# A graph network of five layers: register-table entries of 20 words instead of 17, and one-hots of the third stage made by VectorE

## The diff under test

An entry of the table becomes 20 words long; the registers loaded from it stay 16 or 17. In the third stage the one-hots move from ACT to DVE: in every second pair DVE compares the lane numbers with the local node numbers of four tiles in one instruction, and ACT's three instructions per pair go. The semaphore for the one-hots counts groups of four tiles, and its starting value goes.

```diff
-ENTRY = BODY + 1
+ENTRY = BODY + 4
...
-            sp.sem_inc(hot[2], PAIRS)
...
-                dve.load([node_reg], tbrow[32 * k:32 * k + 1, TURNS * ENTRY + BODY:(TURNS + 1) * ENTRY])
+                dve.load([node_reg], tbrow[32 * k:32 * k + 1, TURNS * ENTRY + BODY:TURNS * ENTRY + BODY + 1])
...
-            def locate(c, i):
+            def hot_quad(c, i):
 
                 par, h = i * CH // U, i * CH % U
+                dve.wait_ge(rec_in[i], c * PER[2] + (BEFORE[2] + PER[2]))
                 if h == 0:
-                    dve.wait_ge(rec_in[i], c * PER[2] + (BEFORE[2] + PER[2]))
                     dve.wait_ge(rec_in[i + 1], c * PER[2] + (BEFORE[2] + PER[2]))
-                    dve.wait_ge(hot[2], c * PAIRS + (U // 2 * (par + 1)))
                     dst_of = rec[:, par * U * RW:(par + 1) * U * RW].bitcast(F32).rearrange("p (t w) -> p t w", w=RW)[:, :, 2]
-                    V.tensor_tensor(local[:, par, :], node0[:, bass.ds(c * BODY + par * U, U)], dst_of, ALU.subtract)\
+                    V.tensor_tensor(local[:, par, :], dst_of, node0[:, bass.ds(c * BODY + par * U, U)], ALU.subtract)\
                         .then_inc(located, 1)
+                    dve.wait_ge(located, c * 2 + (par + 1 + TURNS * 2))
+                V.tensor_tensor(onehot[:, h:h + CH, :], lane[:, :].unsqueeze(1).broadcast_to([P, CH, P]),
+                                local[:, par, h:h + CH].unsqueeze(2).broadcast_to([P, CH, P]), ALU.is_equal)\
+                    .then_inc(hot[2], 1)
...
                     if p % 2 == 0:
-                        locate(c, p // 2)
+                        hot_quad(c, p // 2)
...
-            def hot_pair(c, p):
-
-                h = 2 * p % U
-                act.wait_ge(located, c * 2 + (p // (U // 2) + 1 + TURNS * 2))
-                act.wait_ge(done[2], c * BODY + (2 * p + BODY - U + 2))
-                for t in range(2):
-                    A.activation(onehot[:, h + t, :], lane[:, :], ACT.Abs, bias=local[:, 2 * p // U, h + t:h + t + 1])\
-                        .then_inc(apart, 1)
-                act.wait_ge(apart, c * BODY + (2 * p + 2))
-                A.activation(onehot[:, h:h + 2, :], onehot[:, h:h + 2, :], ACT.Relu, scale=-1.0, bias=ones[:, 0:1])\
-                    .then_inc(hot[2], 1)
...
                     hidden(c, p)
                     gate_of(c, p)
-                    hot_pair(c, p)
...
-                pe.wait_ge(hot[2], c * PAIRS + (p + 1 + PAIRS))
+                pe.wait_ge(hot[2], c * RING + (p // 2 + 1))
```

More of the change, by code:

```diff
@@ L210, in program @@
         located = sem("located")
-        apart = sem("apart")
         ones_in = sem("ones_in")
```

## What the kernel has to compute

```python
edge_index = jnp.stack([src, dst])
x = _layernorm(x + _L0_gnn_ref(x, edge_weight1, L0_gnn_weight, L0_gnn_gate_weight, src, dst, edge_type_16), axis=-1)
x = _layernorm(x + _L1_gnn_ref(x, edge_index, L1_gnn_W, L1_gnn_b), axis=-1)
x = _layernorm(x + _L2_gnn_ref(x, edge_index, edge_attr_64, L2_gnn_W1, L2_gnn_b1, L2_gnn_W2, L2_gnn_b2, L2_gnn_Wg, L2_gnn_bg, L2_gnn_gamma, L2_gnn_beta), axis=-1)
x = _layernorm(x + _L3_gnn_ref(x, edge_index, L3_gnn_W0, L3_gnn_b0, L3_gnn_g0, L3_gnn_beta0, L3_gnn_W1, L3_gnn_b1, L3_gnn_g1, L3_gnn_beta1), axis=-1)

# the third, _L2_gnn_ref, for every edge, summed by destination
ei = jnp.concatenate([x[src], edge_attr], axis=-1)
core = jnp.maximum(ei @ W1 + b1, 0.0) @ W2 + b2
gate = jax.nn.sigmoid(ei @ Wg + bg)
msg = gate * core
agg = jax.ops.segment_sum(msg, dst, num_segments=x.shape[0])
```

## The kernel as it stood

| what | value |
|---|---|
| median time of 3 runs | 7898.25 us (7897.76 to 7906.45) |
| the profiled execution: its time, its span | 7922.67 us, 7920.9 us |
| busy: PE, DVE, ACT, POOL | 5270.3, 4214.5, 2184.2, 5008.0 us |
| chain of waits, share of line 757 (DVEq, the register load) | 10% |
| third stage, 4400 to 5700 us: PE, DVE, ACT, POOL busy | 1166.09, 847.24, 713.35, 586.87 of 1300 us |
| fourth stage, 5700 to 6800 us: PE, DVE, ACT, POOL busy | 689.94, 628.43, 192.93, 786.88 of 1100 us |
| third stage, 4000 to 5500 us: DVE X (L835) waits for POOL rstd (L482) | 206.2 us in 40 waits |
| third stage, 4000 to 5500 us: DVE attr (L975) waits for ACT attr (L1225) | 42.7 us in 39 waits |

### Profiler output for the unedited kernel

The page is one execution under the profiler, slowest core; times in us unless marked ns, Lnnn a source line. Parts: engine busy times, 40 slices in busy tenths (PEclk is TensorE's granted clock), DMA queues, the critical chain, the costliest instruction groups (busy, mean ns, idle before and its releaser), DMA issues.

```text
span 7920.9 us, 128626 instructions
## 1 busy us (share of the span) xinstructions
PE 5270.3 (67%) x22602; PEld 3729.4 (47%) x22602; DVE 4214.5 (53%) x11705; ACT 2184.2 (28%) x4501; POOL 5008.0 (63%) x5181
## 2 busy tenths in 40 slices
PE   6999356565000566667999999999766666566565
PEld 3444233333000334335888888888534343333343
DVE  7700366565000455555666666666555555566665
ACT  3445011111000000002655555555311111133332
POOL 0477677776777777775444444444577777677775
PEclk9999677777555787888999999999877777676776
DMA  6454344444000344445554545555433334433434
GB/s 175 140 155 151 77 110 109 110 110 95 4 3 3 103 116 115 116 117 116 138 131 127 128 125 130 130 129 130 104 108 107 109 108 107 95 111 111 113 110 92
DMA packets 806730, 865.05 MB, mean 109 GB/s; under 512 B 582365, under 2 KB 627251, under 8 KB 794021
## 3 DMA queue, kind: packets, MB, share of 16 engines
q0 software_dynamic: 251904, 656.71, 31.8%
q1 hardware_dynamic: 498374, 60.19, 5.3%
q10 hardware_dynamic: 56412, 147.72, 5.0%
HBM read 713.27 MB, written 148.72 MB: 109 GB/s over the span
## 4 chain that ended last, share of the span: by engine, by line
PE 31%; issue 17%; POOL 14%; DVEq 13%; DMA 11%; DVE 11%; SPq 2%; ACT 1%; POOLq 0%; ACTq 0%
PE ps L1369 17%; POOL r_src L428 11%; DVEq L757 10%; PE ps L1451 4%; DVE acc L790 3%; PE ps L1462 3%; DMA arena<-t_rel,rec 2%; DMA arena<-t_h,rec 2%; POOL arena L452 2%; DMA arena<-t_x,rec 2%; DMA rec<-r_dst 2%; DVE onehot L783 2%; DMA arena<-t_y,rec 2%; PE ps L1387 2%; DVE acc L1010 1%
## 5 line engine op out<-in xcount | busy, mean ns | idle before, releaser
L1369 PE MATMUL ps<-arena,onehot 128*128 128x256 f32 (+1 forms) x4992 | 1886.4, 508 | 1866.9 <-DVE onehot L783 865.7
L1369 PEld LDWEIGHTS ps<-arena,onehot 128*128 128x128 f32 x4992 | 1094.9, 245 | 2579.0 <-issue 1795.3
L790 DVE TENSOR_TENSOR acc<-acc,ps 128x256 f32 (+1 forms) x3328 | 1396.8, 420 | 1035.7 <-PE ps L1369 977.5
L452 POOL DMA_INDIRECT arena<-t_pg,rec x832 | 803.1, 965 | 1080.4 <-DMA rec<-r_dst 489.1
L783 DVE TENSOR_SCALAR onehot<-lane,rec 128x128 f32<-128x128 f32 x2496 | 719.6, 301 | 1187.0 <-DMA rec<-r_src 612.0
L428 POOL DMA_INDIRECT r_src<-scat x800 | 949.9, 1187 | 515.6 <-issue 509.5
L452 POOL DMA_INDIRECT arena<-t_y,rec x832 | 792.9, 953 | 351.1 <-issue 179.9
L452 POOL DMA_INDIRECT arena<-t_rel,rec x832 | 791.8, 952 | 320.8 <-issue 189.6
L452 POOL DMA_INDIRECT arena<-t_x,rec x832 | 792.4, 952 | 294.5 <-issue 168.1
L452 POOL DMA_INDIRECT arena<-t_h,rec x832 | 792.1, 952 | 289.5 <-issue 202.8
L1369 PE MATMUL ps<-arena,early 128*128 128x256 f32 x1664 | 622.7, 505 | 512.9 <-DVE early L780 259.6
(11 more groups left out here) (185 smaller groups left out, 8673.1 us busy)
## 6 DMA issues: line engine op xcount, KB each, us to landing
t_rel<-arena ACTq DMA_DIRECT2D x98, 1024.0 KB, 4.1
rec<-r_dst SPq DMA_DIRECT2D x1664, 3.0 KB
early<-in_edge_attr SPq DMA_DIRECT2D x832, 32.0 KB
arena<-t_rel,rec POOLq DMA_INDIRECT x832
arena<-t_h,rec POOLq DMA_INDIRECT x832
arena<-t_pg,rec POOLq DMA_INDIRECT x832
arena<-t_x,rec POOLq DMA_INDIRECT x832
arena<-t_y,rec POOLq DMA_INDIRECT x832
```

The lines of the kernel that those rows point to most:

```text
L452: pool.indirect_dma_start(out=G[:, s, 0:width], out_offset=None, in_=table, in_offset=bass.IndirectOffsetOnAxis(ap=r[:, column:column + 1] ...
L790: V.tensor_tensor(a, a, bank[:, 0:width], ALU.add).then_inc(done[L], 1)
L1369: T_.matmul(ps[j % 4][:, 0:width], rows_of, G[:, j % U, 0:width], start=True, stop=True).then_inc(summed[L], 1)
```

## Expected

GpSimd's gathers were taken to set the pace outside the third stage, at least 20.0 us a turn. A gain of 145 us there and about zero in the third, taken as 133 us, gave 7765 us, between 7690 and 7840 us.

## On the chip

New time over old: 0.978, so faster.

The changed kernel takes 7726.8 us (7720.2 to 7729.3) against 7898.7 us before: ratio 0.978, 95% interval 0.976 to 0.980, or 172 us less. Its profiled execution has a span of 7727.6 us; that of the kernel before took 24 us more than its median, so differences of the two traces come out somewhat large (193 us).

The account below looks back on a forecast made before the run.

Parts of the forecast that it names:

- Where an entry starts sets the load's length: VectorE's register load opening each turn: 3.83 us in three turns of four, 1.35 us in the fourth; 20-word entries make all short.
- A load gives back only part of its 2.48 us where the gathers pace the loop: Four stages outside the third: each long load returns 0.72 us, in the last stage 1.55 us; 145 us in all.
- The third stage at zero: Third stage: 97 - 106 + 50 us, of which PE, busy 90% there, lets little through; about zero gain.
- what the loads give: Third stage: 39 long loads made short give back up to 39 x 2.48 = 97 us.
- what the comparisons cost: Third stage: DVE's four comparisons per turn cost 141 us; one falls into the wait for GpSimd's rstd, leaving about 106 us.
- what VectorE gets back when ScalarE no longer makes one-hots: Third stage: ACT loses three instructions per pair, and with them most of DVE's wait, about 1 us a turn or 50 us.
- three comparisons a turn on the path: Third stage: of DVE's four comparisons a turn, 0.68 us each, one falls into the rstd wait; the rest cost about 106 us.
- The strongest way to a slower end: Load length doesn't hang on the entry's start, so all comparisons are paid, nothing returns: about 8040 us; slower given 0.04.
- turns with a short load that borrow time from their long neighbours: Short-load turns may borrow from long neighbours, so the sum of -145 us was taken as 133 us.

## Looking back

### Why the prediction was right, and which term was mis-sized

The kernel became faster because VectorE's register loads became short. With the table's entries of 20 words alone the kernel took 7729 us, with both parts of the change 7727 us, and with the one-hots' move alone 7943 us, 42 us more than the 7901 us of the kernel before, run beside it.

**Where an entry starts sets the load's length: right.** The prediction read from the trace that with 17 words every fourth load took 1.35 us and the others 3.83 us, and took the start on a multiple of four words as the reason. The trace of the kernel before bears the reading out over all 260 loads: in each stage one short load is followed by three long ones, from the first turn on, 195 long in all. With 20 words the median of 260 loads is 1.345 us, the most 1.78 us. With the same 20 words, each entry written and read one word later, the least is 3.60 us and the kernel took 8031 us. The Trainium skill, in "Runtime: NRT & Kernel Launch", section "Instruction fetch mechanics", gives about 200 ns per register for a load into registers (TENSOR_LOAD), in bulk too. The same page of the Trainium skill, in section "Terms", speaks of such loads from HBM. The loads here come from SBUF: the long ones, 17 registers in 3.83 us, lie near that figure (0.23 us each), the short ones, 17 registers in 1.35 us, well under half of it (0.08 us each), so the measurement decides here.

**A load gives back only part of its 2.48 us where the gathers pace the loop: right; that the size fits so well is in part luck.** The forecast was 0.72 us for each of a stage's 39 long loads (of 52) in three stages and 1.55 us in the last, 145 us in all, since 16 gathers at 1.25 us hold a turn at 20.0 us or more. The two traces give 36.2 + 23.6 + 30.0 + 55.6 = 145 us. The trace of the kernel before ran 24 us above its median; measured against the four stages of the kernel with the move alone (4356.8 us, same table as before) it is 135 us, since the changed kernel's take 4221.8 us. The first two stages were priced like the fourth, which was too little for the first (36 against 28 us) and too much for the second (24 against 28 us). The prices were each read off two neighbouring turns. Over 50 turns of each stage in the same trace (from load to load, without the first), those after a long load were longer by 1.23, 0.72, 0.84 and 1.71 us, and the same sum would have come to 176 us.

**The third stage at zero: the term that was mis-sized.** The forecast let the third stage gain nothing. It gained 52 us by the traces, and 27 to 37 us by the medians (172 us less the four stages' 135 to 145). The forecast added what the loads give (97 us) to what the comparisons cost (106 us) and what VectorE gets back when ScalarE no longer makes one-hots (50 us), as if each had a price of its own. That makes 41 us, which it then put at about zero, since TensorE was busy 90% of the time there. That last step was wrong: TensorE was busy 1782 of 1944 us before and 1775 of 1892 us after, so it had room to let the gain through. That 41 us lies near what was measured is luck, since the three terms don't have prices of their own:

| third stage, first to last gather | long loads in 3 of 4 turns | short loads |
|---|---|---|
| one-hots on ScalarE | 1944.1 us | 1909.1 us |
| one-hots on VectorE | 1973.7 us | 1892.0 us |

The first figure, 1944.1 us, comes from the trace that ran 24 us long, 10 us of them in the four other stages, and is probably some 10 us too high. With ScalarE's one-hots the short loads give 35 us or somewhat less, at most 0.90 us for each of 39. With VectorE's they give 82 us, 2.1 us each. The likely reason, not shown by a run, is that VectorE with the comparisons has no room left to catch up after a long load. The move costs 30 us by the traces, 42 us by the medians, beside long loads; with short ones it gives 17 us by the traces, which the medians of the two kernels (7729 and 7727 us) don't resolve. VectorE's wait for ScalarE's work, which the forecast priced at 50 us, is indeed gone (43 us of 1500 us before, none after), but its price doesn't show as a gain of that size. Cutting the comparison from 0.69 to 0.17 us returned only 7 to 18 us of 109 us, so three comparisons a turn on the path, as the forecast had it, was wrong once the loads were short.

**The strongest way to a slower end** was that loads don't depend on where the entry starts, with all comparisons paid: about 8040 us. The first half didn't occur. The second was priced too high: the move beside mostly long loads cost 42 us, not 141.

**The sum.** The forecast was 133 us less, the measurement 172 us. The four stages give 135 to 145 us of it; the rest, and most of the difference from the forecast, is the third stage. The forecast took 12 us off the sum of 145, for turns with a short load that borrow time from their long neighbours. They did borrow: before, such turns took 20.11 to 20.21 us in the mean of each of the four stages, and the turns of the changed kernel, all with short loads, 20.20 to 20.34 us. That is 0.05 to 0.19 us for each of 13 turns a stage, some 7 us by this estimate.

What bounds the third stage in the changed kernel was read from the waits alone: DVE waits 185 us of 1500 for GpSimd's rstd, and TensorE is busy 1403 us of 1500. Which of the two to shorten first wasn't tried. In the other four stages little is left to gain from the loads: the 831 steps from gather to gather, at 1.25 us, make 1039 us by estimate, and these stages now take 1049 to 1063 us.

### What to carry to other kernels

When a loop loads a table entry into registers, look at the durations of that load turn by turn, not at their median: a pattern that repeats every few turns points to where the entry starts, and padding the entry is the cheapest trial. A load that blocks an engine is worth its full length only where that engine has no room to catch up; where another engine paces the loop, compare the length of turns with and without it. Two changes that draw on the same engine's room don't add: move work to an engine after its stalls are gone, and price the move with them gone.

### What the runs showed of the hardware

A register load of 17 words from SBUF by VectorE took 1.35 us where its entry started on a multiple of four words of the table, and 3.83 us where not: with a step of 17 words every fourth load was short, with 20 words all, with 20 words and a shift of one word none. The first five loads of a stage are of 16 words. Those of the first stage, with 20 words and then with the shift (least, median, most in ns):

```profile
L755 DVEq TENSOR_LOAD <-tbrow x5: 1096/1104/1133, 870.5 to 956.1; - x5
```

```profile
L755 DVEq TENSOR_LOAD <-tbrow x5: 3602/3611/3628, 866.4 to 955.8; - x5
```

So the 17th word cost about 0.24 us in either kind. The first 16 cost 0.23 us each in the long loads; in the short ones they cost 0.28 us for each four, little more than a single word. That four words come at once in a short load is a reading of these sums; no run tried other lengths. In the last stage both kinds were about 0.2 us longer (1.56 and 4.02 us); why stays open.
